# Another written order of every engine's step in a transformer layer over 32 images

## What was changed

The lists of the five engines are written in another order. No function gets another body, no instruction is added or dropped, and the users of each PSUM bank, ring and buffer keep their order. Some functions cross the end of the list, and so are called with an index one lower at its beginning (`project_v(s, 3)` becomes `project_v(s - 1, 3)` at the top of the next step); the loops run over more steps, in which functions whose index is out of range emit nothing. The diff, engine by engine (SyncE, GpSimd, ScalarE, TensorE, VectorE):

```diff
@@ -381,20 +381,20 @@
                     sp.dma_start(out[s - 2, 1 + t * P:1 + (t + 1) * P, :], h2[:, hp, t, :]).then_inc(out_done[hp], 16)
             def step(s):
+                rotate(s - 1, 6)
+                load(s + 1)
+                store(s - 3, 1)
+                rotate(s - 1, 7)
+                rotate(s, 0)
+                rotate(s, 1)
+                rotate(s, 2)
+                rotate(s, 3)
                 rotate(s, 4)
+                store(s - 2, 0)
                 rotate(s, 5)
-                rotate(s, 6)
-                rotate(s, 7)
-                store(s - 2, 1)
-                load(s + 2)
-                move(s)
-                store(s - 1, 0)
-                rotate(s + 1, 0)
-                rotate(s + 1, 1)
-                rotate(s + 1, 2)
-                rotate(s + 1, 3)
-
-            for s in range(-2, IMAGES + 4):
+                move(s - 1)
+
+            for s in range(-4, IMAGES + 6):
                 step(s)
             sp.wait_ge(out_done[0], 17 * 32)
             sp.wait_ge(out_done[1], 16 * 32)
@@ -473,18 +473,18 @@
             def step(s):
                 row_operators(s + 1)
                 rotate(s, 0)
+                add_bias(s)
                 rotate(s, 1)
                 rotate(s, 2)
+                rotate(s, 3)
                 token_rstd(s - 1)
-                rotate(s, 3)
                 rotate(s, 4)
+                image_rstd(s + 1)
                 rotate(s, 5)
-                image_rstd(s + 1)
-                add_bias(s + 1)
                 rotate(s, 6)
                 rotate(s, 7)
-            for s in range(-1, IMAGES + 3):
+            for s in range(-4, IMAGES + 6):
                 step(s)
@@ -615,68 +615,68 @@
                 ins.then_inc(turned_copied, 1)
             act.wait_ge(prep_done, 1)
             def step(s):
+                to_rotate(s, 0)
+                weights_hi(s - 2, 15)
+                inner_out(s - 2, 1)
                 exps(s - 1, 2)
                 weights_hi(s - 1, 0)
+                to_rotate(s, 1)
                 exps(s - 1, 3)
+                exps(s - 1, 4)
                 weights_hi(s - 1, 1)
-                to_rotate(s, 0)
+                exps(s - 1, 5)
+                to_rotate(s, 2)
                 weights_hi(s - 1, 2)
-                to_rotate(s, 1)
                 attended_hi(s - 2, 3)
-                exps(s - 1, 4)
-                to_rotate(s, 2)
+                to_rotate(s, 3)
                 weights_hi(s - 1, 3)
+                exps(s - 1, 6)
+                exps(s - 1, 7)
                 weights_hi(s - 1, 4)
-                exps(s - 1, 5)
-                exps(s - 1, 6)
-                to_rotate(s, 3)
                 to_rotate(s, 4)
-                exps(s - 1, 7)
+                exps(s - 1, 8)
                 weights_hi(s - 1, 5)
-                exps(s - 1, 8)
+                round_tokens(s - 1)
                 weights_hi(s - 1, 6)
-                round_tokens(s - 1)
                 image_out(s + 1)
+                tokens_out(s - 1)
                 attended_hi(s - 1, 0)
-                tokens_out(s - 1)
-                to_rotate(s, 5)
                 weights_hi(s - 1, 7)
                 exps(s - 1, 9)
+                to_rotate(s, 5)
                 tanh(s - 1, 0)
+                weights_hi(s - 1, 8)
+                exps(s - 1, 10)
                 to_rotate(s, 6)
-                weights_hi(s - 1, 8)
+                exps(s - 1, 11)
+                tanh(s - 1, 1)
                 weights_hi(s - 1, 9)
-                tanh(s - 1, 1)
-                exps(s - 1, 10)
-                exps(s - 1, 11)
                 to_rotate(s, 7)
                 exps(s - 1, 12)
                 values_hi(s, 0)
+                weights_hi(s - 1, 10)
+                attended_hi(s - 1, 1)
                 tanh(s - 1, 2)
-                weights_hi(s - 1, 10)
                 round_inner(s - 1, 0)
                 values_hi(s, 1)
-                attended_hi(s - 1, 1)
                 weights_hi(s - 1, 11)
+                inner_out(s - 1, 0)
+                weights_hi(s - 1, 12)
                 exps(s - 1, 13)
-                inner_out(s - 1, 0)
                 values_hi(s, 2)
-                weights_hi(s - 1, 12)
+                tanh(s - 1, 3)
                 weights_hi(s - 1, 13)
-                tanh(s - 1, 3)
                 exps(s - 1, 14)
                 values_hi(s, 3)
+                exps(s - 1, 15)
                 weights_hi(s - 1, 14)
-                exps(s - 1, 15)
-                round_inner(s - 1, 1)
                 exps(s, 0)
-                attended_hi(s - 1, 2)
-                inner_out(s - 1, 1)
-                weights_hi(s - 1, 15)
                 input_hi(s + 1)
                 exps(s, 1)
-
-            for s in range(-1, IMAGES + 4):
+                attended_hi(s - 1, 2)
+                round_inner(s - 1, 1)
+
+            for s in range(-4, IMAGES + 6):
                 step(s)
@@ -938,78 +938,78 @@
                 ins.then_inc(q2t_ready, 1)
             def step(s):
+                project_v(s - 1, 3)
+                values(s - 2, 12)
+                scores(s - 1, 0)
+                transposes(s - 2, 14)
+                out_transposes(s - 2, 2)
+                turn_input(s)
+                values(s - 2, 13)
+                scores(s - 1, 1)
+                down(s - 2, 0)
+                transposes(s - 2, 15)
                 values(s - 2, 14)
+                project(s, 0)
+                turn_inner(s - 2, 1)
+                scores(s - 1, 2)
+                transposes(s - 1, 0)
+                project(s, 1)
+                down(s - 2, 1)
                 values(s - 2, 15)
                 transposes(s - 1, 1)
-                project(s, 0)
-                scores(s - 1, 2)
+                transposes(s - 1, 2)
+                project(s, 2)
                 values(s - 1, 0)
-                transposes(s - 1, 2)
-                project(s, 1)
+                attention_out(s - 1, 0)
                 out_transposes(s - 2, 3)
-                attention_out(s - 1, 0)
-                project(s, 2)
-                scores(s - 1, 3)
-                transposes(s - 1, 3)
                 values(s - 1, 1)
                 project(s, 3)
+                transposes(s - 1, 3)
+                scores(s - 1, 3)
+                values(s - 1, 2)
                 transposes(s - 1, 4)
-                values(s - 1, 2)
+                attention_out(s - 1, 1)
                 values(s - 1, 3)
-                attention_out(s - 1, 1)
                 attention_out(s - 1, 2)
+                project(s, 4)
                 transposes(s - 1, 5)
-                project(s, 4)
+                scores(s - 1, 4)
                 transposes(s - 1, 6)
                 values(s - 1, 4)
-                scores(s - 1, 4)
                 synthesise(s + 1)
+                turn_tokens(s - 1)
+                scores(s - 1, 5)
+                out_transposes(s - 1, 0)
+                transposes(s - 1, 7)
                 values(s - 1, 5)
-                turn_tokens(s - 1)
-                out_transposes(s - 1, 0)
                 project(s, 5)
-                transposes(s - 1, 7)
-                scores(s - 1, 5)
                 gate_up(s - 1, 0)
+                transposes(s - 1, 8)
                 values(s - 1, 6)
-                transposes(s - 1, 8)
                 project(s, 6)
                 transposes(s - 1, 9)
                 values(s - 1, 7)
                 gate_up(s - 1, 1)
+                project(s, 7)
                 scores(s - 1, 6)
-                project(s, 7)
-                gate_up(s - 1, 2)
+                transposes(s - 1, 10)
                 project_v(s, 0)
-                transposes(s - 1, 10)
                 out_transposes(s - 1, 1)
                 values(s - 1, 8)
                 values(s - 1, 9)
+                gate_up(s - 1, 2)
                 project_v(s, 1)
-                scores(s - 1, 7)
+                transposes(s - 1, 11)
                 values(s - 1, 10)
                 turn_inner(s - 1, 0)
-                transposes(s - 1, 11)
+                transposes(s - 1, 12)
+                scores(s - 1, 7)
                 project_v(s, 2)
-                transposes(s - 1, 12)
+                gate_up(s - 1, 3)
                 values(s - 1, 11)
                 transposes(s - 1, 13)
-                gate_up(s - 1, 3)
-                project_v(s, 3)
-                transposes(s - 1, 14)
-                values(s - 1, 12)
-                down(s - 1, 0)
-                scores(s, 0)
-                turn_input(s + 1)
-                out_transposes(s - 1, 2)
-                turn_inner(s - 1, 1)
-                values(s - 1, 13)
-                transposes(s - 1, 15)
-                scores(s, 1)
-                transposes(s, 0)
-                down(s - 1, 1)
-
-            for s in range(-1, IMAGES + 4):
+
+            for s in range(-4, IMAGES + 6):
                 step(s)
@@ -1363,75 +1363,75 @@
```

(74 more changed lines are left out.)

## What the kernel has to compute

```python
h = _L0_tok_ref(x, ...)                                   # (32, 256, 256), per-image band weights
h = concatenate([cls_tok, h], axis=1)                     # (32, 257, 256)
n = _layernorm(h)
qkv = einsum('bsd,dhf->bshf', n, w_qkv) + b_qkv           # 16 heads, 64 each
q, k = rope(q), rope(k)
scores = einsum('bhqd,bhkd->bhqk', q, k) / sqrt(192) + alibi, causal
h = h + einsum('bshd,hdm->bsm', softmax(scores) @ v, w_out) + b_out
y = act_quant(_layernorm(h))                              # 127 / max|y| per token
h = h + bitlinear(act_quant(silu(y @ wq_gate.T) * (y @ wq_up.T)), wq_down)
```

## Where the time went without the edit

| | before |
|---|---|
| measured time, median of 3 | 2003.78 us |
| span of the profiled execution | 2003.0 us |
| PE busy | 1767.1 us (88%) |
| DVE busy | 1475.4 us (74%) |
| ACT busy | 1354.4 us (68%) |
| POOL busy | 1155.2 us (58%) |
| chain that ended last | PE 45%, DVE 37%, issue 8%, ACT 7% |

### One profiled run, no edit

One profiled execution on the slowest core, in us unless ns is written; L12 is line 12 of the kernel. 1 busy time (PEld: TensorE's weight loads), 2 busy tenths in 40 slices (PEclk: granted clock), 3 DMA queues, 4 the chain that ended last, 5 costly groups with the idle time before them and its releaser, 6 DMA issues.

```text
span 2003.0 us, 49050 instructions
## 1 busy us (share of the span) xinstructions
PE 1767.1 (88%) x16742; PEld 1270.3 (63%) x16742; DVE 1475.4 (74%) x4932; ACT 1354.4 (68%) x3808; POOL 1155.2 (58%) x1291
## 2 busy tenths in 40 slices
PE   1846899999999999999999999999999999999875
PEld 1733566676666666666666666667666666666653
DVE  1361777778778877777877888777778778877675
ACT  0112777777777777777777777777777777777663
POOL 0017776666666667665666666776666566666600
PEclk7867999999999999999999999999999999999997
DMA  9402222122222122222121222222122222122200
GB/s 218 153 6 54 54 55 56 44 54 54 55 53 54 49 56 59 59 49 52 50 58 50 54 52 52 59 60 59 43 54 53 57 52 54 50 55 54 54 7 11
DMA packets 98074, 113.75 MB, mean 57 GB/s; under 512 B 22721, under 2 KB 60066, under 8 KB 97570
## 3 DMA queue, kind: packets, MB, share of 16 engines
q1 hardware_dynamic: 97826, 110.61, 21.7%
HBM read 26.62 MB, written 8.42 MB: 17 GB/s over the span
## 4 chain that ended last, share of the span: by engine, by line
PE 45%; DVE 37%; issue 8%; ACT 7%; SPq 2%; POOL 1%; DMA 0%; DVEq 0%; ACTq 0%; POOLq 0%
PE bank L688 25%; DVE arena L1202 5%; PE bank L794 5%; DVE ptr_l L1210 4%; DVE arena L1352 4%; DVE es L1359 4%; DVE arena L1321 3%; PE bank L847 3%; ACT arena L503 3%; PE bank L917 3%; PE bank L783 3%; PE bank L781 2%; DVE th L1343 2%; DVE xn L1335 2%; DVE ao L1234 2%
## 5 line engine op out<-in xcount | busy, mean ns | idle before, releaser
L452 POOL TENSOR_TENSOR arena<-rq,cos 128x256 f32<-128x256 f32 (+1 forms) x384 | 345.4, 914 | 393.6 <-ACT rq L494 393.6
L503 ACT ACTIVATE arena<-arena,nm 128x129 f32<-128x129 f32 (+1 forms) x1024 | 455.9, 455 | 63.8 <-DVE nm L1202 61.9
L1210 DVE TENSOR_TENSOR ptr_l<-bank,ptr_h 128x384 f16<-128x384 f32 x512 | 281.8, 551 | 250.9 <-ACT ptr_h L513 249.7
L456 POOL TENSOR_TENSOR rot<-rot,sin 128x512 f32<-128x512 f32 x256 | 325.6, 1272 | 167.5 <-DMA rot<-rq 167.4
L688 PE MATMUL bank<-xt_h,weights 128*128 128x256 f16 x2048 | 386.2, 277 | 10.3 <-ACT rq L494 7.6
L494 ACT ACTIVATE rq<-bank,bqk 128x256 f32<-128x256 f32 x512 | 214.1, 470 | 218.3 <-PE bank L688 215.0
L460 POOL TENSOR_TENSOR arena<-arena,rot 128x256 f32<-128x256 f32 (+1 forms) x384 | 331.5, 877 | 37.3 <-POOL rot L456 0.9
L513 ACT ACTIVATE ptr_h<-bank 128x384 f16<-128x384 f32 x512 | 246.0, 488 | 137.3 <-PE bank L688 80.7
L1202 DVE CUSTOM_DVE_ANT_0 arena<-bank,bias 128x129 f32<-128x129 f32 (+1 forms) x1024 | 318.8, 351 | 10.7 <-DVE es L1252 6.9
L688 PE MATMUL bank<-xt_l,weights 128*128 128x256 f16 x1024 | 283.2, 277 | 0.0
L794 PE MATMUL bank<-eye,arena 128*128 128x128 f32 x1536 | 262.4, 280 | 14.6 <-ACT arena L503 12.5
(11 more groups left out here) (186 smaller groups left out, 3224.7 us busy)
## 6 DMA issues: line engine op xcount, KB each, us to landing
rot<-rq SPq DMA_DIRECT2D x1024, 64.0 KB, 2.0
arena<-in_x SPq DMA_DIRECT2D x4, 2048.0 KB, 18.2
xin<-in_x SPq DMA_DIRECT2D x32, 256.0 KB, 2.9
hr<-hr SPq DMA_DIRECT2D x32, 256.0 KB, 2.8
out<-h SPq DMA_DIRECT2D x64, 128.0 KB, 1.9
arena<-in_L_attn_w_qkv SPq DMA_DIRECT2D x2, 1536.0 KB, 6.5
arena<-in_L_attn_w_out SPq DMA_DIRECT2D x1, 1024.0 KB, 10.0
arena<-in_L_ffn_w_gate SPq DMA_DIRECT2D x1, 1024.0 KB, 6.4
```

The source lines that it names most:

```text
L452: ins = pool.tensor_tensor(dst, rq[:, g % 2, :, cols], cos[:, cols].unsqueeze(1).broadcast_to([P, 2, cols.stop - cols.start]), ALU.mult)
L456: pool.tensor_tensor(r, r, sin[:, :].unsqueeze(1).broadcast_to([P, 2, SIDE]), ALU.mult).then_inc(t2_ready, 1)
L503: act.activation(cols, cols, ACT.Exp, bias=nm[:, t, h:h + 1], scale=-1.0, accum_out=rs[:, t, h:h + 1]).then_inc(e_done, 1)
L1210: tt(ptr_l[:, h % PTR_RING], pt_bank[u % 2][:, 0:3 * P].rearrange("p (b n) -> p b n", b=3), ptr_h[:, h % PTR_RING], ALU.subtract).then_inc ...
```

## Measured

New time over old: 0.9618, so faster.

The kernel after takes 1926.09 us (median of 4 runs, 1924.2 to 1927.09), the kernel before 2003.69 us in the same comparison. The ratio is 0.9618 (95% interval 0.9605 to 0.9632): 77.6 us less, 3.8% faster. The forecast was 1980 us, between 1955 and 2010 us.

What follows compares the result with a forecast made beforehand. No single engine was taken to bound the step; VectorE leads one stretch and TensorE follows. Of about 1.2 us per step (40 us over 33 steps) it took 0.7, 23 us, predicting 1980 us, between 1955 and 2010 us.

Steps and rivals of the forecast that it cites:

- the two moves from which it derived a gain: VectorE's gate_up(0) and a pair of score evictions ahead of weights_lo(8); TensorE's gate_up(2) behind project_v(0), an output transposition, two value products.
- the step that failed: Gain taken as a little over half of about 1.2 us per step: 0.7 us per step or 23 us.
- one gap of VectorE: VectorE's 1.95 us idle ahead of weights_lo(8): the 0.68 us gate product and part of the eviction fit, about 1.2 us per step.
- waits to come: Other waits, such as those for ptr_l, 44.3 us in all, will take over; TensorE is nearly full in much of the step.
- The pair of moves that the sum rested on: VectorE's gate_up(0) and evictions into its 1.95 us idle time, TensorE's gate_up(2) later: about 1.2 us per step could come off.
- no busy time goes away: The new order only fills idle time; normalise_image merely moves out of the stretch in which VectorE binds, no size given.
- The way to the other side: turn_input to project(0), only about five functions between: a new wait costing 1.2 us per step beyond the gain gives about 2020 us.

## Afterwards

### Why the prediction was right in direction and wrong in size

In the function names, gate(n) is VectorE's product with ScalarE's tanh(n), TensorE's gate_up(n) the products of the MLP's gate and up halves, and VectorE's gate_up(n) the product that reads the up half and so frees its bank. VectorE's normalise_image scales the next image with a factor that GpSimd's image_rstd delivers.

- **The main cause is the middle of the step as a whole, changed on four engines together.** With the stretch from TensorE's scores(6) to its gate_up(3), and what answers to it on ScalarE, VectorE and GpSimd, in the new order, and nothing else, the kernel before took 1959.2 us instead of 2004.1; with that stretch put back, the kernel after took 2029.4 us instead of 1926.1. The other places are worth another 33.1 us, but only with the new middle; with the old one they cost 25.7 us.
- **The direction and where the chain ran: right, the direction in part by luck.** The prediction said that VectorE leads the stretch in which TensorE waits at gate_up(2), because VectorE had stood idle for a head's weights with a ready gate product behind them. That idle time of 1.95 us is gone in the kernel after, and TensorE's idle time ahead of the gate and up products fell from 51.7 to 5.1 us. But the two moves from which it derived a gain lose 28 us when they are made alone; the gain came with moves that it did not price.
- **The size: wrong, the step that failed.** It took 0.7 us per step, 23 us, for 1980 us. The step became 2.6 us shorter (54.9 to 52.3 us), and the kernel takes 1926.1 us, below the range of 1955 to 2010 us. The term was sized by what fits into one gap of VectorE, 1.2 us, and then cut for waits to come. But TensorE was idle for 3.45 us in the step of the kernel before from which the forecast was made, at several places, and the new lists removed most of it: over the run 46.6 us ahead of the gate and up products and 37.5 ahead of the value products, both mostly waits for VectorE, and 12.9 ahead of the transposes, mostly waits for ScalarE's exponentials. A new wait took back 40.2 us of these.
- **The pair of moves that the sum rested on (gate_up(0) and an eviction into VectorE's gap, TensorE's gate_up(2) later) is no gain by itself.** Alone it made the kernel before slower, 2032.1 us; in the kernel after it is worth 33.1 us (1959.2 us with it put back). A later gate_up(2) makes gate(2) late, and VectorE then waited 1.32 us for the tanh ahead of it, with head 10's weights behind it in the list. VectorE's new list has those weights first. That this order is what the pair lacked is argued from the traces: with the same two moves covered by new places on TensorE and ScalarE, but not on VectorE, the kernel was slower still, 2062.8 us, and gate(2) moved alone was not tried.
- **normalise_image was named and not priced, and the prediction said that no busy time goes away.** Put back behind gate(2) alone, this function costs 37.0 us (1963.1 us), the only function that was moved alone in the kernel after. 22.4 us of that are VectorE's busy time: the function's 64 instructions take 48.1 us there, 25.5 in the kernel after, because GpSimd runs beside them. In the comparison of before and after VectorE's busy time fell by 26.9 us.
- **The way to the other side, shorter distances from the turned input to the first projection, did not bind.** TensorE waited 2.7 us for the subtraction in the whole run (2.0 before). The new wait came elsewhere, ahead of turn_tokens, 46.1 us against 5.9. What a shorter wait there would be worth is not known.
- Not settled: why TensorE's busy time fell by 23.2 us with the same instructions, and which places of SyncE's and GpSimd's lists make up the 18.3 us between 1944.4 us (those two lists old but for an earlier image_rstd, the others new) and 1926.1 us. In the slower of the two, VectorE waited 35.3 us for image_rstd, in the kernel after 2.7 us.

### What to carry to other kernels

Where engines run in-order lists, price a reordering by all the idle time that lies behind the late engine in the step, not by the one gap that is filled, and price each function that leaves the stretch in which that engine has no slack. A list is only good together with the others: moving a consumer earlier without its producer (VectorE's normalise_image without GpSimd's image_rstd) cost 8 us per step here, and two moves that are worth 33.1 us among the new lists lost 28 us among the old. So test such a change by stretches, with all engines changed together, and once added and once taken away.

### What the runs showed of the hardware

Two of VectorE's tensor_scalar forms on SBUF tensors wait for the end of the GpSimd instruction that runs when they start. In the kernel before, GpSimd had an instruction under way at the start of each of the 64 normalise_image instructions (128x256, L1335), and 62 of them ended 0.15 to 0.17 us after it did; their median is 0.81 us. In the kernel after, GpSimd was idle at the start of 61 of the 64, and 60 of these took 0.40 to 0.41 us. It is seen in the timeline of the kernel before:

```profile
1012.29 1.46 POOL L452 TENSOR_TENSOR arena<-rq,cos 128x256 f32<-128x256 f32 x2
1012.64 1.26 DVE L1335 TENSOR_SCALAR xn<-hh,mv,rstd 128x256 f32<-128x256 f32 x2
```

The pair starts at 1012.64 and ends at 1013.90, GpSimd's two products end at 1013.75. A tensor_scalar of only two elements per partition (L1245, which follows the statistics) is held as well: 0.17 us wherever GpSimd is idle at its start, and up to 1.28 us otherwise.

```profile
L1245 DVE TENSOR_SCALAR ve<-mv x65: 169/751/1275, 144.9 to 1973.2; 128x2 f32<-128x2 f32 x65
```

```profile
L1245 DVE TENSOR_SCALAR ve<-mv x65: 168/170/1280, 144.3 to 1893.9; 128x2 f32<-128x2 f32 x65
```

Not every tensor_scalar is held. One of a single element per partition (L1361) takes the same time in all its 66 instructions, though GpSimd runs beside most of them:

```profile
L1361 DVE TENSOR_SCALAR es<-es x66: 213/214/215, 231.0 to 1988.3; 128x1 f32<-128x1 f32 x66
```

VectorE's bn_stats kept its 0.41 us in both kernels. VectorE's busy time fell from 1475.4 to 1448.5 us, 26.9 us, with the same instructions; L1335 makes 16.7 us of that (42.2 to 25.5) and L1245 5.4 us (37.5 to 32.1). A "busy" VectorE is in part a waiting one. The Trainium skill, page "SBUF — State Buffer", section "Who interferes with whom", says that tensor_scalar can enter a mode that takes the port pair VectorE shares with GpSimd, and that whichever of the two issues first holds the pair for its whole instruction; the durations of L1335 and L1245 here agree with it.
